# VectorE writes the factor's turned rows straight into the product buffer

## The diff under test

The second transposition writes its place in `vv` itself. The strip is 32 columns wide in rows of 128, two rows to each index `s`, so with `s` innermost its neighbouring elements lie 256 floats (1,024 bytes) apart in a partition; in the scratch they were next to each other. The semaphore of the scratch, ScalarE's `factor_rows` and the wait in `load_base` go; GpSimd waits for the same transposition as before, under another semaphore's name.

```diff
--- before.py
+++ after.py
@@ -200,7 +200,6 @@
         mv = mb("mv", [P, 2])
         gm_ = mb("gm_", [P, 4])
         cert = mb("cert", [P, 4, EIGHTHS])
-        turned = tt[:, :].rearrange("p (k s) -> p k s", s=H)
         main.close()
 
         near = ExitStack()
@@ -316,7 +315,6 @@
         s_root = sem("s_root")
         s_u = sem("s_u")
         s_urow = sem("s_urow")
-        s_urows = sem("s_urows_turned")
         s_at = sem("s_at")
         s_added = sem("s_added")
         s_vt = sem("s_vt")
@@ -555,7 +553,7 @@
                 if first == 0:
                     for (k, f), n in BASES.items():
                         if n == b - 1 and k < 3:
-                            pool.wait_ge(s_urows, 2 * f + k)
+                            pool.wait_ge(s_urow, 2 * f + k)
                         elif n == b - 1:
                             pool.wait_ge(s_u, b)
                     link(nc.gpsimd.memset(ll[:, :, :], 0.0))
@@ -1129,13 +1127,6 @@
                 nc.scalar.activation(root[:, :], recp[:, :], ACT.Sqrt, scale=1.0 if kind == 3 else 256.0)\
                   .then_inc(s_root, 1)
 
-            def factor_rows(kind, e):
-
-                cols, m = (slice(3 * H, P), 0) if kind == 1 else (slice(0, H), 1)
-                act.wait_ge(s_urows, 2 * e + kind)
-                nc.scalar.activation(vv[:, e % 2, :, m, cols], turned.rearrange("p k s -> p s k"), ACT.Copy)\
-                  .then_inc(s_urow, 1)
-
             for w in range(2):
                 deviation(w)
             for c in range(4):
@@ -1163,7 +1154,6 @@
                     keep_sums("R", g)
                 if t < EIGHTHS:
                     roots(1, t)
-                    factor_rows(1, t)
 
                 if t < EIGHTHS:
                     first_product(t, 0)
@@ -1205,7 +1195,6 @@
                     keep_sums("X", f)
                 if t < EIGHTHS:
                     roots(2, t)
-                    factor_rows(2, t)
 
             for g in range(2):
                 act.wait_ge(s_npicked, g + 1)
@@ -1340,9 +1329,6 @@
                 b = BASES[kind, e]
                 stage, c = {1: ("G", 3), 2: ("D", 3), 3: ("M", 3)}[kind]
                 ve.wait_ge(s_act, ACT_READ[stage, e, c])
-                for (k, f), n in BASES.items():
-                    if n == b - 1 and k < 3:
-                        ve.wait_ge(s_urow, 2 * f + k)
                 nc.vector.transpose(ss, sq_in[:, :, :].rearrange("p s j -> p j s")).then_inc(s_sload, 1)
                 ve.wait_ge(s_sload, b + 1)
                 if kind == 2:
@@ -1389,7 +1375,9 @@
                         ve.wait_ge(s_pe, NUMBER[STAGE_OF[k], f, 3] + 1)
                 nc.vector.transpose(factor_t[:, z, :, :], ll[:, :, :]).then_inc(s_u, 1)
                 if kind < 3:
-                    nc.vector.transpose(turned, ll[:, :, :].rearrange("p i k -> p k i")).then_inc(s_urows, 1)
+                    cols, m = (slice(3 * H, P), 0) if kind == 1 else (slice(0, H), 1)
+                    nc.vector.transpose(vv[:, e % 2, :, m, cols].rearrange("p s k -> p k s"),
+                                        ll[:, :, :].rearrange("p i k -> p k i")).then_inc(s_urow, 1)
 
             for w in range(2):
                 statistics(w)
```

## The computation

```python
def _L0_conv_ref(W):
    m = W.shape[-1]
    I = jnp.eye(m, dtype=W.dtype)
    W_eps = W + EPS * I                      # EPS = 1e-4
    alpha = 2.0 / (_fro(W_eps) + 1e-08)
    X = alpha * jnp.swapaxes(W_eps, -2, -1)
    for _ in range(NUM_ITERS):               # 5
        X = X @ (2.0 * I - W_eps @ X)
    residual = jnp.sqrt(jnp.sum((I - W_eps @ X) ** 2, axis=(-2, -1)))
    invalid = ~jnp.isfinite(X).all(axis=(-2, -1)) | ~jnp.isfinite(residual) | (residual > 1.0)
    X = jax.lax.cond(invalid.any(), lambda x: jnp.where(invalid[..., None, None], jnp.linalg.pinv(W_eps), x), lambda x: x, X)
    return X.astype(orig_dtype)

x = x + _L0_conv_ref(_gn(x))                 # _gn: 8 groups of 2 channels, eps 1e-5
```

## Baseline

| what | before |
|---|---|
| time, median of 3 | 2393.92 us (2389.76 to 2402.49) |
| profiled execution | 2396.22 us, span 2394.4 us |
| VectorE (DVE) busy | 1723.9 us, 72% |
| TensorE (PE) busy | 1468.7 us, 61% |
| GpSimd (POOL) busy | 890.7 us, 37% |
| ScalarE (ACT) busy | 407.0 us, 17% |
| chain that ended last | DVE 39%, PE 31%, issue 13%, POOL 7% |

### One profiled run, no edit

One profiled execution on the slowest core, in us unless ns is written; L12 is line 12 of the kernel. 1 busy time (PEld: TensorE's weight loads), 2 busy tenths in 40 slices (PEclk: granted clock), 3 DMA queues, 4 the chain that ended last, 5 costly groups with the idle time before them and its releaser, 6 DMA issues.

```text
span 2394.4 us, 113942 instructions
## 1 busy us (share of the span) xinstructions
PE 1468.7 (61%) x52024; PEld 1320.9 (55%) x52024; DVE 1723.9 (72%) x4035; ACT 407.0 (17%) x578; POOL 890.7 (37%) x1656
## 2 busy tenths in 40 slices
PE   2165276667657656765676576667433648369993
PEld 2155266556546555654565466556333548369893
DVE  2766988878779878878887788878444247576663
ACT  0021013222312222131222113223102101000000
POOL 0324555435454534545454555545323410000000
PEclk9577578677867777777777678777666758579997
DMA  4312112240331133132303311130020200000000
GB/s 110 85 38 56 54 39 56 66 100 10 68 100 49 39 82 83 21 74 69 79 13 100 71 41 40 37 76 4 3 73 2 56 14 2 10 0 0 0 0 3
DMA packets 282446, 109.18 MB, mean 46 GB/s; under 512 B 277888, under 2 KB 277888, under 8 KB 277888
## 3 DMA queue, kind: packets, MB, share of 16 engines
q1 hardware_dynamic: 279424, 101.62, 17.5%
q10 hardware_dynamic: 2560, 0.53, 0.1%
HBM read 68.16 MB, written 33.95 MB: 43 GB/s over the span
## 4 chain that ended last, share of the span: by engine, by line
DVE 39%; PE 31%; issue 13%; POOL 7%; SPq 3%; DMA 3%; ACT 1%; ACTq 1%; DVEq 0%; POOLq 0%
PE pair L644 19%; DVE hold L1365 9%; DVE tt L1363 9%; PE pair L966 7%; DVE dn L1359 4%; POOL ll L569 3%; POOL tp L567 3%; DVE rec L1357 2%; PE pair L884 2%; DMA out_dram<-xq 2%; DVE ll L1384 1%; DVE stats L1285 1%; DVE hold L1346 1%; DVE gg L1312 1%; PE pair L973 1%
## 5 line engine op out<-in xcount | busy, mean ns | idle before, releaser
L567 POOL TENSOR_TENSOR tp<-dn,ll 128x31 f32<-128x31 f32 (+15 forms) x744 | 362.0, 487 | 637.6 <-DVE dn L1359 608.8
L569 POOL TENSOR_TENSOR ll<-ll,tp 128x31 f32<-128x31 f32 (+15 forms) x744 | 399.1, 536 | 58.3
L1365 DVE TENSOR_TENSOR hold<-hold,tt 128x961 f32<-128x961 f32 (+30 forms) x744 | 384.0, 516 | 25.7
L1363 DVE TENSOR_TENSOR tt<-hold,dn 128x961 f32<-128x961 f32 (+30 forms) x744 | 378.1, 508 | 25.6
L644 PE MATMUL pair<-vv,factor_t 32*32 32x96 f32 (+1 forms) x4096 | 146.4, 308 | 145.5 <-DVE factor_t L1390 138.2
L644 PE MATMUL pair<-rows 32*32 32x64 f32 x8192 | 171.1, 248 | 95.4 <-issue 84.1
L644 PEld LDWEIGHTS pair<-vv,factor_t 32*32 32x32 f32 x4096 | 131.8, 144 | 153.2 <-DVE factor_t L1390 139.6
L644 PEld LDWEIGHTS pair<-rows 32*32 32x32 f32 x8192 | 155.8, 127 | 108.1 <-issue 96.2
L644 PE MATMUL pair<-vv 32*32 32x64 f32 (+1 forms) x8192 | 166.8, 232 | 53.5 <-issue 47.7
L644 PE MATMUL pair<-vv,gg 32*32 32x64 f32 x8192 | 163.8, 243 | 55.1 <-issue 54.9
L644 PEld LDWEIGHTS pair<-vv,gg 32*32 32x32 f32 x8192 | 150.2, 124 | 85.6 <-issue 85.1
(11 more groups left out here) (326 smaller groups left out, 2338.9 us busy)
## 6 DMA issues: line engine op xcount, KB each, us to landing
rows<-normed SPq DMA_DIRECT2D x256, 128.0 KB, 3.2
gx<-x_dram SPq DMA_DIRECT2D x16, 1024.0 KB, 5.0
normed<-gx SPq DMA_DIRECT2D x16, 1024.0 KB, 4.3
xq<-x_dram SPq DMA_DIRECT2D x128, 128.0 KB, 3.0
out_dram<-xq SPq DMA_DIRECT2D x128, 128.0 KB, 2.5
straight<-normed ACTq DMA_DIRECT2D x16, 16.0 KB, 2.0
old<-out_dram SPq DMA_DIRECT2D x16, 16.0 KB, 1.9
xs<-x_dram ACTq DMA_DIRECT2D x16, 16.0 KB, 1.9
```

The source lines that it names most:

```text
L567: link(nc.gpsimd.tensor_tensor(area, dn[:, k, k + 1:H].unsqueeze(2).broadcast_to([P, n, m]), ll[:, k, 0:m].unsqueeze(1).broadcast_to([P, n ...
L569: link(nc.gpsimd.tensor_tensor(ll[:, k + 1:H, 0:m], ll[:, k + 1:H, 0:m], area, ALU.subtract))
L1363: link(nc.vector.tensor_tensor(area, row.unsqueeze(2).broadcast_to([P, n, n]), down.unsqueeze(1).broadcast_to([P, n, n]), ALU.mult))
L1365: link(nc.vector.tensor_tensor(rest, rest, area, ALU.subtract))
```

## Forecast, written ahead of the run

VectorE was taken to set the pace in the turns of the eighths. Removed copies give 3 to 5 us back, strided writes cost 0 to 3 us, giving 2392 us, range 2384 to 2418 us.

## Measured

The edit hardly moved the run time (-0.28%).

| what | before | after |
|---|---|---|
| time, median of 20 runs each | 2396.03 us (2389.76 to 2406.17) | 2390.18 us (2381.05 to 2402.20) |
| ratio after / before, 95% interval | | 0.9972 (0.9962 to 0.9983) |
| profiled execution, span | 2396.22 us, 2394.4 us | 2394.0 us, 2392.3 us |

The kernel is faster by 0.28%, which is 6.7 us of 2396 (4.1 to 9.1 by the interval). The two profiled executions differ by only 2.2 us, so this pair of traces doesn't show the whole of it.

A forecast was written before the change was run, and what follows sets the result against it.

The forecast's parts named there:

- the forecast's sum: Whole kernel: 3 to 5 us back from the removed copies, against 0 to 3 us for the strided writes; 2392 us.
- the copies were almost all off the path: ScalarE's sixteen copies, 32.0 us in all: almost none on the path, VectorE's next load waiting only 3.1 us for one.
- 2.0 us more lie on the path in the first turn: First turn, base 2 with no other base ahead of it: a further copy of 2.0 us lies on the path.
- The 3.1 us of waits that the forecast had beside it: VectorE's load of the next base: waited for ScalarE's copy 3.1 us in the whole span, counted in the gain.
- the strided write runs beside the strided read: Second transposition: stays near 1.9 to 2.1 us, so the new write costs 0 to 3 us over sixteen.
- the danger of 1.7 us each: Transpositions: write pays on top of read, 28 us in sixteen, about 2420 us; slower by over 0.5% had chance 0.24.
- what is added to a transposition is added to the end, 16 times: Transpositions after bases 1 and 2: on the chain that ended last, so any added time lengthens the run 16 times.

## Looking back

### Why the prediction was right, and which of its steps failed

**The outcome was right.** The forecast was a change of nearly nothing, 2392 us with 2384 to 2418 us around it, and most of the chance on a change within 0.5%. Measured were 2390.18 us and a ratio of 0.9972 (0.9962 to 0.9983). The gain is nevertheless larger than the forecast's sum gave: the sum took 2 us off 2393.92 us, a median of three runs, where twenty runs give 2396.03 us and a gain of 6.7 us. That 2392 us came so near is in part luck.

**The main cause of the gain that the runs show.** VectorE's load of the next base no longer waits for ScalarE's copy, in the two places near the end where no statistics of a coming eighth stand between: 3.1 us of wait before, none after. Through these two bases the kernels with the wait take 139.73 us in the mean and those without 135.74 us, 4.0 us less, in four traces of each and with no overlap. The chain that ended last held two of ScalarE's copies in the kernel before, 1.99 and 2.00 us, in just these two places, and holds two there again in each of the three traces with copies put back and a wait for them. When the copies alone were put back the ratio was 0.9983 (0.9967 to 1.0000); with VectorE's wait for them it was 1.0008 (0.9993 to 1.0023). Elsewhere other work of VectorE covers the copy, in thirteen places the statistics of a coming eighth, four instructions of 2.4 us together: with only the fourteen other copies and their waits put back, the trace shows no wait of the load for any of them, and the chain holds none of them.

**That the copies were almost all off the path: right.** ScalarE's 32.0 us of copying went, and 3.1 us of VectorE's waiting with them. In the third to seventh turns the step from the factor of base 1 to that of base 3, behind a copy, took 63.60 to 63.62 us before and 63.59 to 63.63 us after.

**That 2.0 us more lie on the path in the first turn: wrong.** The forecast counted one copy of the first turn as on the path, because base 2 there has no other base ahead of it. But the load of base 2 waits equally long before the change and after it, 9.79 us for ScalarE's last piece of its input:

```profile
155.69 1.92 DVE L1346 STREAM_TRANSPOSE hold<-sq_in 128x1024 f32<-128x1024 f32 x1 [9.79 <-ACT sq_in L1088]
```

```profile
156.82 1.92 DVE L1332 STREAM_TRANSPOSE hold<-sq_in 128x1024 f32<-128x1024 f32 x1 [9.79 <-ACT sq_in L1086]
```

From the factor of base 1 to this load the five traces with a single copy in the first turn take 23.57 to 24.66 us, in the mean 24.20, and the three without a copy 23.93 to 24.21 us, in the mean 24.04: some 0.2 us of the 2.0 us are seen, less than the scatter of 1 us. ScalarE evicts TensorE's first products, and without the copy it waits for TensorE instead, 1.56 us ahead of its second eviction, as the product isn't there yet:

```profile
139.14 0.81 ACT L1076 ACTIVATE vv<-pair 128x768 f32<-128x768 f32 x1 [1.56 <-PE pair L642]
```

What limits this stretch is TensorE's product, not the copy. The 3.1 us of waits that the forecast had beside it are there, and worth 4.0 us.

**That the strided write runs beside the strided read: right in its size.** The transposition went from 1879 to 1915 ns, at the low end of the 1.9 to 2.1 us that were forecast; the price is 36 ns, 0.6 us in sixteen, and the danger of 1.7 us each did not come. The Trainium skill, SBUF — State Buffer, in the section on the DMA port swizzle, says that SBUF has lines of 16 bytes and that each access that crosses to a new one pays. The trace agrees for the read: 1240 ns with neat rows on both sides, 1879 ns with 128 bytes between the elements read. For the write with 1,024 bytes between neighbours, beside such a read, the measurement decides: 36 ns. No run has such a write beside a neat read, so whether the read hides its cost or it has hardly any isn't shown.

**That what is added to a transposition is added to the end, 16 times: right for most, not for all.** Done twice, they took the ratio from 0.9972 to 1.0138, some 40 us for the 31 us of added instructions; the trace of that kernel is 27.1 and 32.0 us longer than two traces of the changed one. From the factor of base 1 to that of base 3 each of seven turns grew by 1.9 to 2.4 us. Two of the sixteen don't show: the last one, and the first turn's after base 1. The latter delays the load of base 2 (25.57 us from the factor of base 1 with it doubled, 24.21 and 23.93 us without), but the step to the factor of base 2 took 91.01 us with it doubled and 91.29 and 90.96 us without. That step ends in 13 to 17.6 us in which VectorE waits for a square root of ScalarE, which stands in ScalarE's queue behind the evictions of TensorE's products for the next eighth. The chain that ended last runs through TensorE there, so in this stretch VectorE doesn't set the pace.

**What stays open.** By the traces the gain is 4.0 us less 0.6 us, 3.4 us. The runs gave 6.7 us (4.1 to 9.1), and in a second session a ratio of 0.9976 (0.9961 to 0.9991), 5.7 us (2.2 to 9.3). The second holds 3.4 us, the first just doesn't. ScalarE's freed time in the other turns isn't seen in the traces: no copy stands in the chain that ended last where the copies are back without waits, or where only the fourteen others are. From base 2 of the first eighth to base 2 of the seventh, five traces with the copies take 1273.7 us in the mean and three without 1275.2 us, but single ones lie from 1269.1 to 1279.4 us, so a share of some us there isn't excluded. The run times of these two kernels, 0.9983 and 0.9994, have intervals that hold a share and none. Three copies in a place cost 60 us, but there they stand in the chain in fifteen of sixteen places, and VectorE's wait for the root of the variance grew to 61.2 us; with no copy it is 9.7 us and with one 9.3 us. The mean granted clock of the runs is 0.764 in the changed kernel and 0.763 in the one before, in the second session 0.765 and 0.764; single runs of the changed kernel scatter from 0.757 to 0.769, so whether a part of the gain lies there is open too.

### What to carry to other kernels

When a copy on an idle engine is removed, ask in which iterations its consumer has nothing else to do: here fourteen of sixteen copies were covered by other work, mostly 2.4 us of statistics, and the two in the last full turn, where that work has run out, gave the 4 us. The chain that ended last named these two before anything was changed: it held two copies of the sixteen. If a transposition already reads with a stride, let it write to its place with one as well, and look at its duration: here that cost 36 ns of 1.9 us. A test that enlarges a suspected cost is only worth what the slack around it allows: 2 us in a place were hidden, 6 us in a place cost 60 us.

### What the runs showed that was not expected

In the first turn the time from `factor_t` of base 1 to that of base 2 differs by 2.6 us between eight traces, and goes with TensorE's granted clock in the stretch from 160 to 180 us, where it squares the first blocks: 93.54 us at 0.60 and 92.76 us at 0.57, 91.29 and 90.96 us at 0.91. The work in that stretch is the same in all. At the end of the step VectorE waits 14.4 to 17.6 us for a square root of ScalarE that stands behind evictions of TensorE's products, and the chain that ended last runs through TensorE here, so TensorE's pace decides. But a ninth trace, of the kernel with the transposition done twice, doesn't follow: 91.01 us at 0.65. The clock of this one stretch doesn't settle the time by itself. The windows by stage (us, each engine's busy time, then the granted clock, the share of DMA and GB/s), in the run with all copies and waits back:

```profile
160.00:180.00 20.00, 17.35 (x694) 16.32 (x696) 18.89 (x33) 2.43 (x3) 6.85 (x17) 0.57 0.04 7
```

and in the changed kernel:

```profile
160.00:180.00 20.00, 14.30 (x766) 13.06 (x765) 18.86 (x34) 2.43 (x3) 6.84 (x17) 0.91 0.03 6
```

TensorE does more matmuls in less busy time at 0.91 than at 0.57, shares of the full 2.4 GHz: the first is the upper of the clock's two levels for most of the stretch, the second the lower one, 1.2 GHz, for most of it. In the 25 us ahead of it TensorE was busy for 23.02 us in the one and 22.68 us in the other. Of the eight traces, the five with a copy in the first turn had 0.57 to 0.85 here and took 91.39 to 93.54 us, and the three without had 0.83 to 0.91 and took 90.96 to 91.68 us; the ninth has no copy and had 0.65. Whether the copy has a part in the clock was not settled.
